# A graph network block on one core: second norm, first z products and attention front end joined into one pipeline over groups of 500 nodes

**Profiler page.** How to read it: one execution, slowest core, us unless ns; L and a number is a source line. 1 busy time by engine, 2 the same in 40 slices (tenths; PEclk the granted TensorE clock), 3 DMA queues, 4 the chain that set the end, 5 groups by cost and what they waited for, 6 DMA issues and landing times. The chain is left out here.

```text
span 2176.4 us, 24479 instructions
## 1 busy us (share of the span) xinstructions
PE 1663.1 (76%) x8144; PEld 998.0 (46%) x8144; DVE 1217.3 (56%) x2736; ACT 543.7 (25%) x859; POOL 1115.7 (51%) x890
## 2 busy tenths in 40 slices
PE   6994655545543787999999843889998998999277
PEld 6971222212211563555555433775556555555145
DVE  6877867766775555777777631554544122344511
ACT  4001101110110125666666421221222001100042
POOL 0868878878886787888888786700000000000065
PEclk9556878777766657999999965889999999999679
DMA  6356788788877412221111110034432444475121
GB/s 179 82 136 176 216 222 232 208 227 217 223 202 204 98 36 50 36 34 32 35 35 26 33 37 1 2 77 105 112 83 68 129 124 98 131 187 151 57 65 28
DMA packets 200468, 239.12 MB, mean 110 GB/s; under 512 B 69342, under 2 KB 177257, under 8 KB 195121
## 3 DMA queue, kind: packets, MB, share of 16 engines
q1 hardware_dynamic: 128463, 177.63, 31.2%
q0 software_dynamic: 71920, 60.43, 12.3%
HBM read 150.80 MB, written 86.24 MB: 109 GB/s over the span
## 5 line engine op out<-in xcount | busy, mean ns | idle before, releaser
L717 POOL DMA_INDIRECT adjacency<-all_cell_val,all_cell_idx x400 | 526.0, 1315 | 143.4 <-issue 121.0
L283 POOL DMA_INDIRECT edge_ring<-b_rows,all_src_idx x400 | 494.8, 1237 | 187.1 <-issue 169.1
L1614 PE MATMUL bank<-sage_adj,sage_zh 125*128 125x448 f16 x1050 | 370.1, 352 | 3.2 <-DVE sage_zl L1681 3.2
L1614 PE MATMUL bank<-sage_adj,sage_zl 125*128 125x448 f16 x1050 | 369.9, 352 | 0.0
L1956 POOL DMA_INDIRECT ffn_rows<-x_rows,ffn_idx x13 | 15.8, 1214 | 669.0 <-DVE ffn_idx L1845 665.4
L537 DVE SCALAR_TENSOR_TENSOR edge_ring<-edge_ring,w_keep 125x256 f32<-125x256 f32 x399 | 192.8, 483 | 128.9 <-DMA edge_ring<-b_rows,all_src_idx 105.9
L1216 ACT ACTIVATE bank<-bank,w_shift,w_scale 128x448 f32<-128x448 f32 x224 | 146.9, 696 | 76.8 <-PE bank L730 76.8
L1614 PEld LDWEIGHTS bank<-sage_adj,sage_zh 125*128 125x128 f16 x1050 | 102.6, 98 | 101.2 <-issue 6.6
L1614 PEld LDWEIGHTS bank<-sage_adj,sage_zl 125*128 125x128 f16 x1050 | 102.7, 98 | 99.1 <-issue 5.8
L692 DVE SCALAR_TENSOR_TENSOR edge_junk<-bank,all_key_c,all_later 125x400 f16<-125x400 f32 x232 | 145.6, 628 | 0.0
L767 PE MATMUL bank<-mix_hn,w_fc 128*128 128x448 f32 x168 | 81.0, 648 | 63.3 <-DVE mix_hn L653 63.3
(11 more groups left out here) (466 smaller groups left out, 3197.5 us busy)
## 6 DMA issues: line engine op xcount, KB each, us to landing
sage_adj<-adjacency SPq DMA_DIRECT2D x105, 490.0 KB
...
edge_ring<-b_rows,all_src_idx POOLq DMA_INDIRECT x400, 6.9
adjacency<-all_cell_val,all_cell_idx POOLq DMA_INDIRECT x400, 2.6
...
```

Of the source, the lines that this page charges most:

```text
L283: nc.gpsimd.indirect_dma_start(ring[:, k % RING, :], None, dram.rows[:, :], bass.IndirectOffsetOnAxis(ap=c.src_idx[:, k:k + 1], axis=0)).t ...
L717: nc.gpsimd.indirect_dma_start(dram.adj_flat, bass.IndirectOffsetOnAxis(ap=c.cell_idx[:, k:k + 1], axis=0), c.cell_val[:, k:k + 1], None). ...
L1614: ins = mm(ps[4 * b + h][:, 0:T], z[:, g * JG + j, half(h)], adj[g][:, j, :], start=(g == 0 and j == 0 and z is zh), stop=False)
```

**Starting point.**

| what | value |
| --- | --- |
| median of 3 runs | 2178.35 us (2178.28 to 2181.20) |
| the profiled execution | 2178.27 us |
| its span | 2176.4 us, mean granted clock 0.836 |
| busy share PE / DVE / ACT / POOL | 76 / 56 / 25 / 51 % |
| indirect scatters into the matrix (POOL, L717) | 400, 526.0 us busy, from 710.1 to 1407.3 us |

**Task.**

```python
N, E, D = 3125, 50000, 256
xn = layernorm(x)
x = x + edge_max_gnn(xn, src, dst) + channel_attention_and_mlp(xn)
x = x + experts(layernorm(x))                       # 8 experts
xn = layernorm(x)                                   # "second norm"
# three SAGE layers, the same edges in each:
#   h = segment_sum(h[src], dst) / max(deg, 1) @ Wl.T + bl + h @ Wr.T
# attention, 4 heads of 32:
#   r = xn / max(norm(xn), 1e-12) * g_pre * 16;  q, k, v = split(r @ w_qkv)
#   q = softmax(q, over a head's 32 channels) * 32**-0.5
#   k = softmax(concat(mem_k, k), over the nodes);  v = concat(mem_v, v)
#   context = k @ v.T per head;  out = rmsnorm((context.T @ q) @ w_out + b_out) * g_out
x = x + sage3(xn) + out + xn
x = x + ffn_of_the_best_1561_nodes(layernorm(x))
```

**Change tried.**

`norm`, `split_weights` and `mix1` are replaced by one block, `between`, with all 102 remaining scatters beside it. It goes through seven groups of 500 nodes: in step t it makes the mean and variance of group t, scales it, makes the z products and q, k, v of group t - 1 (all three projections at once, in node rows, as three products of 16-bit halves instead of one of 32 bits), turns the keys of group t - 2 to take their maximum, and turns the queries of group t - 3. The length for the attention's norm is taken from the same variance sums and applied as q, k, v leave PSUM. The exponential of the keys and the context follow behind the loop, and the sum over the keys is a column of ones beside v. The weights are split one 256 x 256 matrix a step. Layer 0 of `sage` has no z products of its own and loads the degree row itself; in all layers the `extra` product goes to bank 6, and the tiles wait for the folded row at the end of their products instead of ahead of them. Some tiles share memory.

```diff
@@ build: buffers, loads and calls @@
-            w.rd = g.sb("rd", [P, NP])
+            z = [g.sb(n, [B, NB + 1, D], F16) for n in ("zh", "zl")]
+            big = g.sb("big", [P, NB * (3 * H + 1)])
+            rows = big[0:B, :].rearrange("p (j f) -> p j f", f=3 * H + 1)
...
-                norm(nc, c, 2, lambda pool: place_cells(nc, c, dram, pool, 298, 356), [
...
-                split_weights(nc, "split2", [(f[n][:], W[0][:], W[1][:], mats, 16 * 6) for n, W in enumerate((w.gl, w.gr))])
-            mix1(nc, c, w, qT, ctx, lambda pool: place_cells(nc, c, dram, pool, 356, L))
...
+                between(nc, c, w, z, rows, f, qT, ctx, (first, rest), lambda pool: place_cells(nc, c, dram, pool, 298, L))
+            w.rd = big[:, 0:NP]
...
+            sage(nc, c, w, dram, 0, z, fold, extra, (qT, ctx, big[:, free:free + 6 * T]))
@@ norm, mix1, split_weights: deleted; between: new @@
+def between(nc, c, w, z, rows, staged, qT, ctx, loads, beside):
...
+    pieces = [(staged[n][:, k], W[0][:, k], W[1][:, k]) for n, W in enumerate((w.gl, w.gr)) for k in range(3)]
...
+block.gpsimd(beside)
...
+@block.tensor
+def _(pe):
+    def qkv(j):
+        if j >= 2:
+            pe.wait_ge(odd_out if j % 2 else even_out, j // 2)
+        product3(nc, ps[5 + j % 2][0:B, 0:3 * H], [(c.yh[:, k, tok(j)], c.yl[:, k, tok(j)]) for k in range(KH)],
+                 [(mh[:, k, :], ml[:, k, :]) for k in range(KH)]).then_inc(qkv_done, 1)
+    for t in range(G4 + 3):
+        if t < G4:
+            if t:
+                pe.wait_ge(centred, t)
+            product(nc, ps[0][:, 0:wide(t)], [c.mean_w[:]] * KH, [c.xT[:, k, at(t)] for k in range(KH)]).then_inc(mean_done, 1)
+        if 2 <= t <= G4 + 1:
+            g = t - 2
+            pe.wait_ge(even_out, (WC * g + size(g) + 1) // 2)
+            pe.wait_ge(odd_out, (WC * g + size(g)) // 2)
+            if g:
+                pe.wait_ge(k_max, g)
+            for i, j in enumerate(blocks(g)):
+                ins = nc.tensor.transpose(ps[7][:, B * i:B * (i + 1)], rows[:, j, H:2 * H], c.ident[0:B, 0:B])
+            ins.then_inc(k_turned, 1)
+        if t >= 3:
+            g = t - 3
+            pe.wait_ge(q_norm, g + 1)
+            pe.wait_ge(scaled, min(t, G4))
+            if g:
+                pe.wait_ge(qT_out, g)
+            for i, j in enumerate(blocks(g)):
+                ins = nc.tensor.transpose(ps[2][:, B * i:B * (i + 1)], rows[:, j, 0:H], c.ident[0:B, 0:B])
+            ins.then_inc(q_turned, 1)
+        if 1 <= t <= G4:
+            pe.wait_ge(lowed, t)
+            if t == 1:
+                pe.wait_ge(split_low, 1)
+            for p in pairs(t - 1):
+                if p >= 2:
+                    pe.wait_ge(zl_out, p - 1)
+                for i, j in enumerate(range(NB)[of_pair(p)]):
+                    ins = product3(nc, ps[3 + p % 2][0:B, D * i:D * (i + 1)], [(c.yh[:, k, tok(j)], c.yl[:, k, tok(j)]) for k in range(KH)],
+                                   [(w.gl[0][:, 0, k, :], w.gl[1][:, 0, k, :]) for k in range(KH)])
+                ins.then_inc(z_done, 1)
+        if t < G4:
+            pe.wait_ge(sq_ready, t + 1)
+            if t:
+                pe.wait_ge(sd_ready, t)
+            for i, j in enumerate(blocks(t)):
+                ins = product(nc, ps[1][0:B, i:i + 1], [sq[:, k, B * i:B * (i + 1)] for k in range(KH)], [c.mean_w[:, 0:1]] * KH)
+            ins.then_inc(var_done, 1)
+        if t == 1:
+            pe.wait_ge(m_low, 1)
+        if 1 <= t <= G4:
+            for j in blocks(t - 1)[0:2]:
+                qkv(j)
+        if t < G4:
+            pe.wait_ge(rs_ready, t + 1)
+            if t >= 3:
+                pe.wait_ge(qT_out, t - 2)
+            elif t:
+                pe.wait_ge(scaled, t)
+            for i in range(size(t)):
+                ins = nc.tensor.transpose(ps[2][:, B * i:B * (i + 1)], rs[:, i:i + 1].to_broadcast([B, P]), c.ident[0:B, 0:B])
+            ins.then_inc(spread, 1)
+        if 1 <= t <= G4:
+            for j in blocks(t - 1)[2:]:
+                qkv(j)
+    pe.wait_ge(mx_ready, 1)
+    nc.tensor.transpose(ps[7][0:B, 0:P], nmx[:, 0:1].to_broadcast([P, B]), c.ident[:]).then_inc(mx_spread, 1)
...
+    pe.wait_ge(zl_out, PAIRS)
+    for j in range(NB):
+        if j % 5 == 0:
+            pe.wait_ge(e_ready, j // 5 + 1)
+        nc.tensor.matmul(ps[3][:, 0:P + 1], rows[:, j, H:2 * H], rows[:, j, 2 * H:3 * H + 1], start=(j == 0), stop=False)
...
+@block.scalar
+def _(act):
...
+    def split(n):
+        src, hi, _ = pieces[n]
+        a(hi, src, ACT.Copy, scale=WS).then_inc(split_high, 1)
+    def qkv_even(j):
+        act.wait_ge(qkv_done, j + 1)
+        act.wait_ge(r_ready, j // WC + 1)
+        a(rows[:, j, 0:3 * H], ps[5][0:B, 0:3 * H], ACT.Identity, scale=r[:, j:j + 1]).then_inc(even_out, 1)
+    for t in range(G4 + 3):
+        if t < G4:
+            act.wait_ge(centred, t + 1)
+            if t:
+                act.wait_ge(var_done, t)
+            a(sq[:, :, 0:wide(t)], y[:, :, at(t)], ACT.Square).then_inc(sq_ready, 1)
+        if t >= 3:
+            act.wait_ge(q_turned, t - 2)
+            nc.scalar.copy(qT[:, at(t - 3)], ps[2][:, 0:wide(t - 3)]).then_inc(qT_out, 1)
+        if 1 <= t <= G4:
+            for p in pairs(t - 1):
+                act.wait_ge(z_done, p + 1)
+                n = len(range(NB)[of_pair(p)])
+                nc.scalar.copy(zh[:, of_pair(p), :], ps[3 + p % 2][0:B, 0:n * D].rearrange("p (j d) -> p j d", d=D)).then_inc(zh_out, 1)
+        if t < G4:
+            act.wait_ge(var_done, t + 1)
+            if t:
+                act.wait_ge(r_ready, t)
+            a(sd[:, 0:size(t)], ps[1][0:B, 0:size(t)], ACT.Sqrt, bias=c.eps5[0:B, 0:1])
+            a(sdv[:, 0:size(t)], ps[1][0:B, 0:size(t)], ACT.Sqrt, scale=float(D)).then_inc(sd_ready, 1)
+        if 1 <= t <= G4:
+            for j in blocks(t - 1)[0::2]:
+                qkv_even(j)
+        if t < G4:
+            act.wait_ge(scaled, t + 1)
+            nc.scalar.copy(c.yh[:, :, at(t)], y[:, :, at(t)]).then_inc(high, 1)
+        if 1 <= t <= G4:
+            q = rows[:, WC * (t - 1):WC * (t - 1) + size(t - 1), 0:H]
+            act.wait_ge(q_less, t)
+            a(q, q, ACT.Exp).then_inc(q_exp, 1)
+        if t == 0:
+            act.wait_ge(first_in, 16 * len(loads[0]))
+            split(0)
+            act.wait_ge(m_scaled, 1)
+            nc.scalar.copy(mh[:], w.mqkv[:]).then_inc(m_high, 1)
+        elif t < len(pieces):
+            if t == 1:
+                act.wait_ge(w.loaded, w.total)
+            split(t)
+    act.wait_ge(mx_ready, 1)
...
+    for i in range(5):
+        k = rows[:, 5 * i:5 * i + 5, H:2 * H]
+        act.wait_ge(k_less, i + 1)
+        a(k, k, ACT.Exp).then_inc(e_ready, 1)
+@block.vector
+def _(dve):
...
+    def qkv_odd(j):
+        dve.wait_ge(qkv_done, j + 1)
+        v.tensor_scalar(rows[:, j, 0:3 * H], ps[6][0:B, 0:3 * H], r[:, j:j + 1], None, ALU.mult).then_inc(odd_out, 1)
+    def low(n):
+        src, hi, lo = pieces[n]
+        dve.wait_ge(split_high, n + 1)
+        v.scalar_tensor_tensor(lo, src, WS, hi, ALU.mult, ALU.subtract).then_inc(split_low, 1)
...
+    for t in range(G4 + 2):
+        if t < G4:
+            dve.wait_ge(mean_done, t + 1)
+            for h in range(KH):
+                ins = v.tensor_tensor(y[:, h, at(t)], c.xT[:, h, at(t)], ps[0][:, 0:wide(t)], ALU.subtract)
+            ins.then_inc(centred, 1)
+        if t >= 2:
+            g = t - 2
+            dve.wait_ge(k_turned, g + 1)
+            v.tensor_reduce(mx8[:, g:g + 1], ps[7][:, 0:wide(g)], AX.X, ALU.max).then_inc(k_max, 1)
+        if 1 <= t <= G4:
+            for p in pairs(t - 1):
+                dve.wait_ge(zh_out, p + 1)
+                n = len(range(NB)[of_pair(p)])
+                v.tensor_tensor(zl[:, of_pair(p), :], ps[3 + p % 2][0:B, 0:n * D].rearrange("p (j d) -> p j d", d=D),
+                                zh[:, of_pair(p), :], ALU.subtract).then_inc(zl_out, 1)
+        if t < G4:
+            dve.wait_ge(sd_ready, t + 1)
+            if t:
+                dve.wait_ge(spread, t)
+            v.reciprocal(rs[:, 0:size(t)], sd[:, 0:size(t)]).then_inc(rs_ready, 1)
+        if 1 <= t <= G4:
+            for j in blocks(t - 1)[1:2]:
+                qkv_odd(j)
+        if t < G4:
+            dve.wait_ge(spread, t + 1)
+            for h in range(KH):
+                ins = v.tensor_tensor(y[:, h, at(t)], y[:, h, at(t)], ps[2][:, 0:wide(t)], ALU.mult)
+            ins.then_inc(scaled, 1)
+        if 1 <= t <= G4:
+            for j in blocks(t - 1)[3:]:
+                qkv_odd(j)
+        if t < G4:
+            dve.wait_ge(high, t + 1)
+            dve.wait_ge(scaled, t + 1)
+            v.tensor_tensor(c.yl[:, :, at(t)], y[:, :, at(t)], c.yh[:, :, at(t)], ALU.subtract).then_inc(lowed, 1)
+            dve.wait_ge(rs_ready, t + 1)
+            step(v.tensor_tensor(nr[:, 0:size(t)], sdv[:, 0:size(t)], rs[:, 0:size(t)], ALU.mult))
```

(204 more changed lines are left out.)

128 lines of the change are left out of this document (9 added, 119 removed).

**Estimate beforehand.** It took the unbroken scatters to bound the stage before the first SAGE layer. Gains of 36 us there, 4 at the layer's head and 2 in later layers sum to 42, 2136 us; predicted 2137, range 2126 to 2156 (8 in 10).

**Outcome.** The edit saved 1.6% of the run time.

| what | before | after |
| --- | --- | --- |
| median | 2179.05 us (2178.28 to 2181.20, 4 runs) | 2145.81 us (2143.4 to 2148.21, 4 runs) |
| ratio | 1 | 0.9841, 95% interval 0.9824 to 0.9858 |
| span of the profiled execution | 2176.4 us | 2141.7 us |

The account below looks back on a forecast made before the run.

Parts of the forecast that it names:

- That scatters and not computation would bound the joined block: Between experts and first SAGE layer: unbroken scatters, not the pipeline, set the end, starting the layer about 36 us earlier.
- TensorE's work in the block: Norm, attention and z products before the first SAGE layer: 126 us of TensorE work against 157 us available.
- the scatters end at 1244.45 + 102 x 1.49, some 1397: Last 102 GpSimd scatters, one every 1.49 us without a break, end at some 1397; the block ends about 1401.
- the landing: End of the joined block: the last scatter has landed 3 to 4 us after the scatters end.
- The head of the SAGE layer, 4 us: Start of the first SAGE layer: 17 us of z products go, column and degree row loads add waits; 4 us gained.
- The wait for the column: Head of the first SAGE layer: the column load takes about 11 us and its product waits for it bare.
- The degree row, put at 7 us: Head of the first SAGE layer: 1.6 MB queued behind the column at 220 GB/s, another 7 us before the adjacency tiles.
- The later layers, 1 us each: SAGE layers after the first: tiles no longer wait for the fold's low part, 1 us gained in each.
- The rival in which TensorE's clock falls to 0.50: Joined block: single buffers passed among three engines stretch 126 us to 181, kernel about 2203 us; slower given 0.04.

**Why the prediction was nearly right, and which term was off.**

- That scatters and not computation would bound the joined block: right. In the kernel after the pipeline is done at 1385.7 us and the SAGE layer starts at 1407.6. Without the last 48 scatters the kernel took 2123.4 us, 22.4 us less. TensorE's work in the block was put at 126 us and came to 107; with 22 us of slack that changed nothing.
- The main cause of the 33 us: the first adjacency load can only go once the last scatter has landed. Before, the scatters stood still for 10.1 us between two blocks, and after their end 28.8 us passed, with the rest of the attention, before the layer's first load. Now they run unbroken, in 158.6 us instead of 164.0 with the pause, and the load goes out 5.2 us after their end: 29.0 us earlier, counted from the first scatter. The pipeline's arithmetic is not needed for most of it: the kernel before, with only its border moved so that the norm block has 24 scatters and the attention block 78, took 2160.8 us against 2181.6 for the kernel before beside it, and started the layer 20.5 us earlier.
- The step that missed, by size: "the scatters end at 1244.45 + 102 x 1.49, some 1397", with the layer at 1401, 36 us earlier. From their first to their end they took 158.6 us instead of 152, to 1402.4, and the layer started at 1407.6, 29 us earlier by the count above. The 1.49 us was the spacing of the first scatters, which nothing held; a term for held ones was put at nothing. The trace before already had five of 1.27 to 2.04 us among its 102, and they start inside VectorE operations with two inputs in SBUF, as here (GpSimd, then VectorE):

```profile
1260.86 2.04 POOL L717 DMA_INDIRECT adjacency<-all_cell_val,all_cell_idx  x1 [0.30 <-issue]
```

```profile
1260.66 1.19 DVE L865 TENSOR_TENSOR all_a<-all_yn,all_a 128x1000 f16<-128x1000 f32 x1
```

In the new block VectorE has more such operations beside the scatters, and each scatter that starts in one is kept until 1.06 us after its end. The excess over 1.187 us a scatter was 7.0 us, which covers the miss of 6.6 us, and the landing took 5.2 us where about 4 were counted. An example of the kernel after, VectorE's timeline:

```profile
1290.46 1.20 DVE L1416 TENSOR_TENSOR all_a<-all_yn,all_a 128x1000 f16<-128x1000 f32 x1
...
1292.07 0.67 DVE L1436 TENSOR_REDUCE between_qm<-w_big 125x16 f32<-125x512 f32 x1
1292.78 0.69 DVE L1437 TENSOR_TENSOR w_big<-w_big,between_qm 125x512 f32<-125x512 f32 x1
```

A scatter that started at 1290.64, 0.18 us into L1416, took 2.09 us and ended 1.07 us behind that operation. One of 1293.03 started inside L1437, which ends at 1293.47, and took 1.50. All 19 long scatters start inside such an operation and end 1.05 to 1.07 us behind it (for one of them, of 1.24 us, it is a `TENSOR_SCALAR` whose second input is a column of scales), and no other of the 102 takes over 1.20 us. With 20 additions of two SBUF tiles put in, the six scatters that started in one were held by 0.08 to 0.27 us each; with 20 maxima over one SBUF tile in the same places, none of eleven scatters beside them was. So the cause of the 7 us is shown row by row; a kernel with the holds all taken away was not run.
- The page "SBUF — State Buffer" of the Trainium skill, section "Who interferes with whom", says that a VectorE instruction with two SBUF inputs contends with a GpSimd instruction that reads SBUF. A scatter takes its indices and values from SBUF, and the rows agree: 2.09 us against 1.19 us, and scatters beside operations with a PSUM operand stayed at 1.19 us.
- The head of the SAGE layer, 4 us: 3.2 us. The right sum came from two terms that were off. The wait for the column was 13.7 us where 11 were counted, and its product took 7.1 us because it started at half the clock (a matmul every 0.21 us, later every 0.11). The degree row, put at 7 us in front of the tiles, cost them 0.4 us at most, since it moved at up to 376 GB/s while TensorE was busy with the column's product. So that this sum came near was luck. With the z products put back the head was 3.7 us longer, not 17, since they run while the column is loading.
- The later layers, 1 us each: 0.8 us in layer 1 and 1.4 us from layer 2 on. From the evacuation of layer 0's tile 0 to the end the kernel before took 687.5 us and, with its border moved, 690.0; the kernel after took 685.6, and four with the same layers 684.3 to 686.0. So some gain is seen, and which wait gave it was not tested.
- The rival in which TensorE's clock falls to 0.50 did not come: the clock was 0.71, 0.78 and 0.80 in the pipeline's three parts, and TensorE was busy 107 us of 143 there.
